# Embedding gathers of the last two batch chunks issued without waiting for earlier landings

## The chip, the cores and the metric

One core of a Trainium2 chip runs the whole program. The metric is the device time of one execution in microseconds (us), the median of several runs. Lower is better.

## What is computed

For each of 2048 rows, 39 ids pick one 64-wide row from each of 39 tables. Each picked row is summed to one number, all 741 pairs of these numbers are multiplied, 16 dense values are appended, and three dense layers follow.

```python
s = jnp.sum(e, axis=-1)                      # e: 2048 x 39 x 64, gathered rows
z = s[:, _ROW] * s[:, _COL]                  # 741 products
h = jnp.concatenate([z, dense_ctx], axis=1)
h = jnp.maximum(h @ W_top1 + b_top1, 0.0)    # 757 -> 512
h = jnp.maximum(h @ W_top2 + b_top2, 0.0)    # 512 -> 256
y = h @ W_top3                               # 256 -> 1
```

## The kernel before

The batch is worked in 4 chunks (c = 0 to 3) of 512 rows, each of 4 tiles (t = 0 to 3) of 128 rows. The 28 small tables are loaded whole, summed row by row, and looked up on TensorE with one-hot matrices (`hot` makes one on VectorE, `look` multiplies it with the summed table, `pick` on VectorE keeps the wanted column, `sum_lanes` collects a chunk's picks). Some of the 8 middle-sized tables are treated alike (`mid_hot`, `mid_look`, `mid_pick`): 1 of them in chunk 0, 4 in chunk 1, 5 in chunks 2 and 3. What is left of the middle tables ("a") and the 3 large tables ("b") are gathered row by row with indirect DMAs from GpSimd (POOL). One such gather fetches 128 rows of 256 bytes, one for each batch row of a tile. In chunks 2 and 3 each tile has 3 gathers of kind a and 3 of kind b, so that these two chunks have 48 of the 116 gathers.

GpSimd issues them in one fixed order: the a gathers of the chunk's four tiles (`fetch_a`, issued at L451), then the b gathers (`fetch_b`, L466). Ahead of each gather it waits until the gather issued two places before has landed: within a tile by L448 and L463, over the border of two tiles by `group_ahead_landed`. A tile of chunks 2 and 3 also waits at its start until the sum that last read its ring place is done (`a_summed`, `b_summed`; the ring has 8 places, so that it is the tile two chunks earlier). Each gather raises a semaphore of its tile by 16 when it has landed.

VectorE sums a landed tile with `sum_a` (L611) and `sum_b` (L617), splits the sums of a chunk (`split_a`, `split_b`), TensorE turns them (`turn_a`, L1203, `turn_b`, L1210), selects the factors (`sel`, L1235), VectorE multiplies them (`multiply`, L646) and splits the product (`z_low`, L652), and TensorE works layer 1 (`L1`, L1256 to L1260: three products for each of 6 row blocks and 4 column blocks), layer 2 (`L2`, L1276 to L1280) and `y` (L1288). The order on every engine is written out by hand, and chunks are interleaved: VectorE has `sum_a(2, t)` between the `hot` and `pick` steps of chunk 2 and the multiplications of chunk 1. The part of that order that the text speaks of is

```python
            sum_a(2, 2)
            pick(2, 2, G1)
            hot(2, 4)
            pick(2, 3, G0)
            hot(2, 5)
            hot(2, 6)
            sum_a(2, 3)
            pick(2, 4, G1)
            pick(2, 5, G0)
            h1_low(1, 0)
            pick(2, 6, G1)
```

and on TensorE `L1(1, 5, 0)`, `look(2, 4)`, `look(2, 5)`, `L1(1, 5, 1)`, `L1(1, 5, 2)`, `look(2, 6)`, `L1(1, 5, 3)`, `L2(1, 0, 0)`, `sum_lanes(2)`. `look(2, 6)` waits for `pick(2, 4)`, and `L2(1, 0, 0)` for `h1_low(1, 0)`. SyncE (SP) loads tables, and later the one-hot material: `load_shelves(3, 0..3)` each follow a `look` of chunk 2 (or the last of chunk 1), and `load_mid_shelves(3)`, `load_slots(3)` and `load_shelves(3, 4..6)` follow `mid_look(2, 3)`. They all move data on the same DMA engines as the gathers.

Of the kernel before, what the change touches and what calls it, by code (L numbers as in the profile page):

```python
# [93 lines left out]
HOTS = 8  # L94
ROW_RING = 2 * TILES
ZS, ZRING = 3, 4
SPREAD_FIELDS = {0: NE, 1: 4 * PER_GROUP}
SPREAD = [(c, f) for c in (0, 1) for f in list(range(SPREAD_FIELDS[c])) + list(range(NE, NE + SUMMED[c]))]
SLOT_SPREAD = 2
# [9 lines left out]
def build_tower(nc, ids_rows, ids_cols, dense_rows, early_tabs, mid_tabs, gathered, w1, w2, fconst, bconst, out):  # L109
    with ExitStack() as ctx:  # L110
# [140 lines left out]
        def spread_group(c, g):  # L251
            return c < 2 and g * PER_GROUP < SPREAD_FIELDS[c]

# [11 lines left out]
        def rows_a(c, x):  # L265
            return 16 * sum((NA - SUMMED[k] + 1 - x) // 2 for k in range(c % 2, c + 1, 2))

        def rows_b(c, x):
            return 16 * ((NB + 1 - x) // 2) * (c // 2 + 1)
# [150 lines left out]
        @block.gpsimd  # L420
        def _(pool):
            def group_ahead_landed(c, t, kind, j):
                n = c * TILES + t
                if t:
                    of, n = kind, n - 1
                elif kind == "b":
                    of, n = "a", n + TILES - 1
                else:
                    of, c, n = "b", c - 1, n - 1
                slot = n % ROW_RING  # L430
                if of == "a":
                    x = (NA - SUMMED[c] - 2 + j) % 2
                    pool.wait_ge(rows_a_in[slot][x], rows_a(c, x))
                else:
                    x = (NB - 2 + j) % 2
                    pool.wait_ge(rows_b_in[slot][x], rows_b(c, x))

            def fetch_a(c, t):
                n = c * TILES + t
                slot = n % ROW_RING  # L440
                if c == 1 and t == 0:
                    pool.wait_ge(w1_split, KCH - 1)
                if c >= 2:
                    pool.wait_ge(a_summed, n - ROW_RING + 1)
                for j in range(NA - SUMMED[c]):
                    i = SUMMED[c] + j
                    if j >= 2:
                        pool.wait_ge(rows_a_in[slot][j % 2], rows_a(c - 2, j % 2) + 16 * (j // 2))  # L448
                    elif n:
                        group_ahead_landed(c, t, "a", j)  # L450
                    pool.indirect_dma_start(rows[:, slot, i, :], None, gathered[i],  # L451
                                            bass.IndirectOffsetOnAxis(ap=idc[:, n, i:i + 1], axis=0)
                                            ).then_inc(rows_a_in[slot][j % 2], 16)

            def fetch_b(c, t):
                n = c * TILES + t
                slot = n % ROW_RING
                if c >= 2:
                    pool.wait_ge(b_summed, n - ROW_RING + 1)
                for j in range(NB):  # L460
                    i = NA + j
                    if j >= 2:
                        pool.wait_ge(rows_b_in[slot][j % 2], rows_b(c - 2, j % 2) + 16 * (j // 2))  # L463
                    else:
                        group_ahead_landed(c, t, "b", j)
                    pool.indirect_dma_start(rows[:, slot, i, :], None, gathered[i],  # L466
                                            bass.IndirectOffsetOnAxis(ap=idc[:, n, i:i + 1], axis=0)
                                            ).then_inc(rows_b_in[slot][j % 2], 16)

            pool.memset(tparts[:, :, :], 0.0)  # L470
            pool.memset(aparts[:, :, 0:ONE_ROW], 0.0)
            pool.memset(aparts[:, :, ONE_ROW:], 1.0)
            pool.memset(bparts[:, :, :, :], 0.0).then_inc(cleared, 1)
            pool.wait_ge(idc_in, 16)
            for c in range(CHUNKS):
                for t in range(TILES):
                    fetch_a(c, t)
                for t in range(TILES):
                    fetch_b(c, t)
# [1430 lines left out]
```

## Time and profile before

| | us |
|---|---|
| median of 3 runs (lowest to highest) | 271.08 (270.53 to 271.18) |
| span of the profiled execution, first to last instruction | 269.0 |
| TensorE busy in it | 193.9 |
| VectorE busy | 145.7 |
| GpSimd busy (nearly all of it issue of gathers) | 117.8 |
| ScalarE busy | 81.2 |

The span leaves out what lies ahead of the first and behind the last instruction. A busy share is an average over stages with different limits, so it is read stage by stage. The idle time that a row names stands ahead of its instruction, with what ended it behind the arrow. Clock shares are of TensorE's full 2.4 GHz.

### The profile page before, as it was taken

The numbers are of one execution on the slowest core, as the hardware profiler recorded it, in microseconds if no ns is written. First come the engines' busy times: TensorE is split into PE (matmuls) and PEld (weight loads), VectorE is DVE, ScalarE is ACT, GpSimd is POOL, SyncE is SP. The second block draws the span as 40 slices with busy tenths as digits, with TensorE's granted clock in tenths as the row PEclk, the third lists the DMA queues.
The fourth block names the chain that finished last, engine by engine and source line by source line (L and its number), as shares of the span: only waits on it lengthen the run. The fifth ranks groups of instructions, "written<-read, shape, count | busy, mean of one in ns | idle before, by whom it ended". The sixth has DMA issues, their size and how long they took to land.

```text
span 269.0 us, 4409 instructions
## 1 busy us (share of the span) xinstructions
PE 193.9 (72%) x1646; PEld 121.9 (45%) x1659; DVE 145.7 (54%) x384; ACT 81.2 (30%) x144; POOL 117.8 (44%) x124
## 2 busy tenths in 40 slices
PE   0677860688953845799983136959967999898995
PEld 0442410115740234465771024635744685576783
DVE  1132623985537457568940325958842799574440
ACT  0354681573003803006320002202420231353332
POOL 6234333777235263543411256647575236642000
PEclk9995975557995557979996558995995799999999
DMA  7989995112994926295899811341111781100000
GB/s 268 386 264 298 398 406 226 20 22 45 389 336 129 343 63 202 73 299 218 268 372 283 208 27 20 105 171 20 27 21 22 210 280 22 23 16 15 2 0 0
DMA packets 13557, 43.70 MB, mean 162 GB/s; under 512 B 3216, under 2 KB 4256, under 8 KB 13408
## 3 DMA queue, kind: packets, MB, share of 16 engines
q1 hardware_dynamic: 9392, 39.42, 41.7%
q0 software_dynamic: 3712, 3.81, 6.7%
q8 instruction: 13, 0.21, 0.3%
q10 hardware_dynamic: 432, 0.19, 0.3%
q14 instruction: 8, 0.07, 0.1%
HBM read 43.14 MB, written 0.27 MB: 161 GB/s over the span
## 4 chain that ended last, share of the span: by engine, by line
DMA 57%; PE 12%; issue 11%; POOL 10%; another core or an unknown queue 4%; DVE 4%; ACT 1%; POOLq 0%; DVEq 0%
DMA rows<-tab,idc 56%; POOL rows L451 7%; POOL rows L466 4%; PE ph L1256 3%; PE ph L1257 3%; PE ph L1260 3%; DMA idc<-ids_cols 1%; DVE z L646 1%; PE ph L1280 1%; PE ph L1276 1%; PE ph L1277 1%; ACT h L971 1%; DVE hots L564 1%; DVE picked L591 0%
## 5 line engine op out<-in xcount | busy, mean ns | idle before, releaser
L451 POOL DMA_INDIRECT rows<-tab,idc x68 | 69.3, 1019 | 74.6 <-DMA rows<-tab,idc 61.8
L466 POOL DMA_INDIRECT rows<-tab,idc x48 | 46.0, 959 | 51.6 <-DMA rows<-tab,idc 41.7
L1256 PE MATMUL ph<-z_hi,w_hi 126*128 126x512 f32 (+1 forms) x96 | 46.9, 488 | 4.6 <-DVE z L646 2.2
L1260 PE MATMUL ph<-z_lo,w_hi 126*128 126x512 f32 (+1 forms) x96 | 42.2, 440 | 7.4 <-DVE z_lo L652 7.4
L1257 PE MATMUL ph<-z_hi,w_lo 126*128 126x512 f32 (+1 forms) x96 | 41.4, 432 | 0.0
L1260 PEld LDWEIGHTS ph<-z_lo,w_hi 126*128 126x128 f32 (+1 forms) x96 | 20.4, 212 | 13.6 <-DVE z_lo L652 8.6
L1256 PEld LDWEIGHTS ph<-z_hi,w_hi 126*128 126x128 f32 (+1 forms) x96 | 20.4, 213 | 12.3 <-issue 6.0
L617 DVE TENSOR_REDUCE bsum<-rows 128x3 f32<-128x192 f32 x16 | 5.6, 352 | 36.4 <-DMA rows<-tab,idc 36.4
L564 DVE TENSOR_SCALAR hots<-hots,fc 125x2048 bf16<-125x2048 bf16 x28 | 20.8, 755 | 7.3 <-ACT hots L906 7.3
L611 DVE TENSOR_REDUCE asum<-rows 128x3 f32<-128x192 f32 (+2 forms) x16 | 6.8, 433 | 31.3 <-DMA rows<-tab,idc 31.3
L591 DVE SCALAR_TENSOR_TENSOR picked<-slot_b,fc,g 128x512 bf16<-128x512 bf16 x28 | 20.3, 741 | 5.3 <-PE g L1170 5.3
L1257 PEld LDWEIGHTS ph<-z_hi,w_lo 126*128 126x128 f32 (+1 forms) x96 | 20.7, 216 | 3.4
L963 ACT ACTIVATE h_hi<-ph 128x512 fp32r<-128x512 f32 x16 | 9.6, 598 | 41.7 <-PE ph L1260 27.8
L957 ACT CAST z_hi<-z 126x512 fp32r<-126x512 f32 (+1 forms) x24 | 14.8, 621 | 23.2 <-DVE z L646 21.7
L601 DVE SCALAR_TENSOR_TENSOR mid_picked<-bc,mid_slot,g 128x100 f32<-128x100 bf16 x60 | 15.2, 313 | 10.8 <-remote 8.7
L1170 PE MATMUL g<-hots,tparts 125*32 125x512 bf16 x112 | 12.1, 442 | 12.0 <-DVE picked L591 8.8
L1149 PE MATMUL ph<-stage,fc 128*32 128x96 f32 (+2 forms) x378 | 10.9, 265 | 10.0 <-DMA bc<-bconst 8.5
L906 ACT CAST hots<-s 128x512 bf16<-128x512 f32 x28 | 15.2, 591 | 8.4 <-PE s L1132 4.7
L652 DVE TENSOR_TENSOR z_lo<-z,z_hi 126x512 fp32r<-126x512 f32 (+1 forms) x24 | 16.2, 685 | 2.6 <-ACT z_hi L957 2.3
L1149 PE MATMUL g<-stage,fc 128*32 128x100 f32 x378 | 13.6, 280 | 5.3 <-issue 5.3
L646 DVE TENSOR_TENSOR z<-factors,s 126x512 f32<-126x512 f32 (+1 forms) x24 | 15.8, 680 | 2.4 <-PE s L1235 1.4
L906 ACT CAST hots<-g 128x512 bf16<-128x512 f32 x16 | 8.9, 587 | 22.8 <-PE g L1132 15.2
(88 smaller groups left out, 264.7 us busy)
## 6 DMA issues: line engine op xcount, KB each, us to landing
stage<-middle SPq DMA_DIRECT2D x17, 800.0 KB
hots<-shelf_scratch SPq DMA_DIRECT2D x17, 512.0 KB, 9.7
stage<-early SPq DMA_DIRECT2D x3, 768.0 KB
stage<-middle SPq DMA_DIRECT2D x3, 750.0 KB
stage<-early SPq DMA_DIRECT2D x3, 640.0 KB
rows<-tab,idc POOLq DMA_INDIRECT x116
slot_b<-slot_scratch SPq DMA_DIRECT2D x8, 224.0 KB, 12.2
stage<-early SPq DMA_DIRECT2D x3, 512.0 KB
```

The source lines that it names most:

```text
L451: pool.indirect_dma_start(rows[:, slot, i, :], None, gathered[i], bass.IndirectOffsetOnAxis(ap=idc[:, n, i:i + 1], axis=0)).then_inc(rows_ ...
L466: pool.indirect_dma_start(rows[:, slot, i, :], None, gathered[i], bass.IndirectOffsetOnAxis(ap=idc[:, n, i:i + 1], axis=0)).then_inc(rows_ ...
L564: dve.tensor_scalar(hots[0:SHELVES, u % HOTS, :, :], hots[0:SHELVES, u % HOTS, :, :], fc[0:SHELVES, C_PART:C_PART + 1], None, ALU.is_equal ...
L591: dve.scalar_tensor_tensor(out=picked[:, g, :], in0=slot_b[:, g, :], scalar=fc[:, j:j + 1], in1=bank[:, :], op0=ALU.is_equal, op1=ALU.mult ...
L601: dve.scalar_tensor_tensor(out=mid_picked[:, n % 2, i, :], in0=slots, scalar=mid_slot[:, c * TILES + t, i:i + 1], in1=bank[:, (i - a) * WM ...
L646: dve.tensor_tensor(z[0:KROWS[k], n % ZS, :], factors[0:KROWS[k], f, :], SEL_BANKS[(at - 1) % 2][0:KROWS[k], :], ALU.mult).then_inc(z_read ...
L652: dve.tensor_tensor(z_lo[0:KROWS[k], n % ZRING, :], z[0:KROWS[k], n % ZS, :], z_hi[0:KROWS[k], n % ZRING, :].bitcast(F32), ALU.subtract).t ...
L906: act.copy(to, bank[:, :]).then_inc(shelf_copied, 1)
L1149: mm = pe.matmul(bank[j * LANE:(j + 1) * LANE, 0:w], band, stage[:, q, (r * 4 + j) * w:(r * 4 + j + 1) * w], start=(x == 0), stop=(x == PA ...
L1256: pe.matmul(ph[m][:, :], hi, z_hi[0:n, zi, :], start=(k == 0), stop=False)
L1257: pe.matmul(ph[m][:, :], lo, z_hi[0:n, zi, :], start=False, stop=False)
L1260: mm = pe.matmul(ph[m][:, :], hi, z_lo[0:n, zi, :], start=False, stop=(k == KCH - 1))
```

## The change

For chunks 2 and 3 neither kind of gather waits for an earlier gather. The waits on `a_summed` and `b_summed` stay, and so do all waits of chunks 0 and 1.

```diff
+PACED = 2
@@ fetch_a
-                    if j >= 2:
+                    if c < PACED and j >= 2:
                         pool.wait_ge(rows_a_in[slot][j % 2], rows_a(c - 2, j % 2) + 16 * (j // 2))
-                    elif n:
+                    elif c < PACED and n:
                         group_ahead_landed(c, t, "a", j)
@@ fetch_b
-                    if j >= 2:
+                    if c < PACED and j >= 2:
                         pool.wait_ge(rows_b_in[slot][j % 2], rows_b(c - 2, j % 2) + 16 * (j // 2))
-                    else:
+                    elif c < PACED:
                         group_ahead_landed(c, t, "b", j)
```

## Rows read from the trace of the kernel before

**Rows 1.** The page: the span, and the chain that ended last, by line.

```profile
span 269.0 us, 4409 instructions
...
DMA rows<-tab,idc 56%; POOL rows L451 7%; POOL rows L466 4%; PE ph L1256 3%; PE ph L1257 3%; PE ph L1260 3%; DMA idc<-ids_cols 1%; DVE z L646 1%; PE ph L1280 1%; PE ph L1276 1%; PE ph L1277 1%; ACT h L971 1%; DVE hots L564 1%; DVE picked L591 0%
```

**Rows 2.** Groups of GpSimd's instructions, 161 to 246 us: busy, mean ns, idle before.

```profile
L451 POOL DMA_INDIRECT rows<-tab,idc x24 | 24.1, 1005 | 22.0 <-DMA rows<-tab,idc 15.6 <-issue 4.0 <-DVE asum L611 2.4
L466 POOL DMA_INDIRECT rows<-tab,idc x24 | 23.2, 965 | 15.1 <-issue 7.6 <-DMA rows<-tab,idc 7.5
```

**Rows 3.** Timeline of GpSimd: start, duration, instruction, idle before.

```profile
161.14 0.95 POOL L451 DMA_INDIRECT rows<-tab,idc  x1 [1.01 <-DMA rows<-tab,idc]
162.39 1.10 POOL L451 DMA_INDIRECT rows<-tab,idc  x1 [0.30 <-issue]
...
172.88 1.20 POOL L451 DMA_INDIRECT rows<-tab,idc  x1 [0.30 <-issue]
...
179.48 1.02 POOL L451 DMA_INDIRECT rows<-tab,idc  x1 [0.30 <-DMA rows<-tab,idc]
...
208.39 0.94 POOL L451 DMA_INDIRECT rows<-tab,idc  x1 [0.76 <-DMA rows<-tab,idc]
...
215.65 0.95 POOL L451 DMA_INDIRECT rows<-tab,idc  x1 [5.07 <-DMA rows<-tab,idc]
218.96 1.43 POOL L451 DMA_INDIRECT rows<-tab,idc  x1 [2.36 <-DVE asum L611]
...
243.59 0.94 POOL L466 DMA_INDIRECT rows<-tab,idc  x1 [0.42 <-DMA rows<-tab,idc]
```

**Rows 4.** Timeline of VectorE: sums of gathered tiles.

```profile
177.99 0.35 DVE L611 TENSOR_REDUCE asum<-rows 128x3 f32<-128x192 f32 x1 [3.37 <-DMA rows<-tab,idc]
...
182.09 0.35 DVE L611 TENSOR_REDUCE asum<-rows 128x3 f32<-128x192 f32 x1 [0.42 <-DMA rows<-tab,idc]
...
183.67 0.68 DVE L657 SCALAR_TENSOR_TENSOR h_lo<-ph,h_hi 128x512 fp32r<-128x512 f32 x1
...
230.89 0.35 DVE L617 TENSOR_REDUCE bsum<-rows 128x3 f32<-128x192 f32 x1 [1.43 <-DMA rows<-tab,idc]
...
246.06 0.35 DVE L617 TENSOR_REDUCE bsum<-rows 128x3 f32<-128x192 f32 x1 [3.17 <-DMA rows<-tab,idc]
```

**Rows 5.** Timeline of TensorE around the ends of chunks 1 and 2.

```profile
179.83 0.40 PE L1170 MATMUL g<-hots,tparts 125*32 125x512 bf16 x4 [1.85 <-DVE hots L564]
181.16 0.62 PE L1170 MATMUL g<-hots,tparts 125*32 125x512 bf16 x4 [0.93 <-DVE hots L564]
...
186.56 0.63 PE L1276 MATMUL ph<-h_hi,w_hi 128*128 128x512 f32 x1
...
232.04 0.82 PE L1185 MATMUL g<-picked,bc 128*32 128x512 bf16 x8 [0.92 <-DVE picked L591]
...
247.72 0.38 PE L1210 MATMUL g<-bc,bparts 128*69 128x128 bf16 x4 [0.58 <-DVE bparts L512]
```

**Rows 6.** Busy time by stretch: length, each engine, granted clock, DMA share, GB/s.

```profile
181.10:187.40 6.30, 6.24 (x20) 3.90 (x20) 5.00 (x9) 1.79 (x3) 4.08 (x5) 0.51 0.11 21
187.40:198.00 10.60, 10.59 (x86) 7.73 (x84) 9.48 (x33) 3.01 (x5) 6.85 (x8) 1.00 0.12 25
...
211.20:231.00 19.80, 19.17 (x140) 13.04 (x138) 16.52 (x54) 6.30 (x11) 8.32 (x8) 1.00 0.52 147
...
247.70:263.00 15.30, 15.28 (x69) 12.38 (x71) 6.63 (x10) 5.33 (x9) 0.00 (x0) 1.00 0.00 1
```

**Rows 7.** Timelines of SP and VectorE: the load for chunk 3 and its first reader.

```profile
207.66 0.32 SPq L334 DMA_DIRECT2D mid_hots<-shelf_scratch  x1
...
213.63 0.89 DVE L572 TENSOR_SCALAR mid_hots<-mid_hots,fc 125x2560 bf16<-125x2560 bf16 x1 [1.52 <-DMA mid_hots<-shelf_scratch]
```

**Rows 8.** The chain that ended last, in order of time: two of its pieces.

```profile
193.87 4.77 another core or an unknown queue
...
200.11 5.28 another core or an unknown queue
```

## Prediction

> **What bounds the kernel now.** I read the page's chain first: by line, 56% of the span is the landing of gathers, behind each of which GpSimd waits before it issues another [rows 1]. A chain that is drawn back through GpSimd does not say, though, that all of this would be saved. Chunks 0 and 1 keep their waits, and the chain reaches the first gather of chunk 2 only at 161.14 us [rows 3]. Nothing ahead of that can move. So the question is what the 48 gathers behind it hold up.
>
> The second view is GpSimd's groups in the stretch from 161 to 246 us: 24.1 + 23.2 us of issue and 22.0 + 15.1 us of idle time [rows 2]. The first gather starts at 161.14 and the last at 243.59 [rows 3]. Two gathers with nothing between them are 1.25 us apart (161.14 and 162.39 [rows 3]). 47 such steps are 58.8 us, so the last one would start near 219.9 instead of 243.59, some 24 us earlier. This is the gain of GpSimd, and not of the kernel.
>
> The third view, the one that decides, is what VectorE and TensorE do with the landed rows. TensorE is busy for 10.59 of 10.60 us from 187.4 to 198.0, for 19.17 of 19.80 from 211.2 to 231.0 and for 15.28 of 15.30 from 247.7 to 263.0, each time with the full clock granted [rows 6]. There an earlier gather is worth nothing. It is worth something only where TensorE stands idle, or runs at half clock, because a sum was late. The trace has three such places.
>
> **The change part by part.** (A) What is removed are up to three waits for a tile of three gathers, 16 tiles in all; no instruction that computes and no transfer is added or taken away. The wait for the ring place stays. It asks for sums of two chunks earlier, which I take as met: the last of them, of chunk 1, are done by about 162 us, and only the last b gathers of chunk 3 need these.
>
> (B) The end of chunk 1's layer 1. VectorE stands idle for 3.37 us ahead of `sum_a(2, 2)` at 177.99 and 0.42 us ahead of `sum_a(2, 3)` at 182.09 [rows 4]. The `pick` and `hot` steps queued behind it are late, so TensorE idles 1.85 us and 0.93 us ahead of `look(2, 4)` and `look(2, 5)` [rows 5]. After that it works from 181.1 to 187.4 with a granted clock of 0.51, its lower level of 1.2 GHz [rows 6]: 6.24 busy us that would be 3.1 at the full level. The first product of `L2(1, 0, 0)` starts at 186.56 [rows 5].
>
> Without the waits, the twelfth gather of chunk 2, the last that `sum_a(2, 3)` needs, goes out 11 steps of 1.25 us behind the first: 13.75 us after 161.14 is 174.9, or 174.2 if the first goes 0.71 earlier (its idle 1.01 less the 0.30 of an unhindered one [rows 3]). I take 174.5. Its landing is bounded by rows. One issued at 179.48 was summed at 182.09, 2.61 us later; one issued at 172.88, beside the loads of `load_shelves(3, 1..3)`, at 177.99, 5.11 us later [rows 3, 4]; one issued at 208.39, beside the larger loads, released GpSimd only at 215.65, after 7.26 us [rows 3]. Those shelf loads still run at 174.5, so I take 5.11 and keep 2.61 and 7.26 for the range. `sum_a(2, 3)` then starts at 179.6. The tile before it was issued 3.75 us earlier, ahead of most of the load, and I let it land in time for its sum, which VectorE reaches at 177.99 - 3.37 = 174.6.
>
> From `sum_a(2, 3)` to the end of `h1_low(1, 0)` VectorE takes 183.67 + 0.68 - 182.09 = 2.26 us [rows 4], so that ends at 181.9. TensorE, no longer idle and at the full clock, is there with `look(2, 4)` to `L1(1, 5, 3)` by about 181.1 (the 5.4 us from 181.16 to 186.56 [rows 5] halve to 2.7, and the start moves to about 178.4). So VectorE decides, and `L2(1, 0, 0)` starts at 181.9 instead of 186.56: **4.7 us**. What comes next is saturated [rows 6] and moves along whole. With a landing of 7.26 us `sum_a(2, 3)` starts at 181.8, TensorE has idled again and runs at the lower level, and I put the start of `L2(1, 0, 0)` at 184.4: 2.2 us is the low end. With 2.61 TensorE decides, at 181.1: 5.5 us is the high end.
>
> (C) The end of chunk 2. VectorE waits 1.43 us ahead of `sum_b(3, 0)` at 230.89 [rows 4], and `pick(3, 6)` stands behind it. TensorE idles 0.92 us for that pick [rows 5]: **0.9 us** off.
>
> (D) The last tile. `sum_b(3, 3)` at 246.06 waited 3.17 us [rows 4], but TensorE had layer 1 work meanwhile and idled only 0.58 us ahead of `turn_b(3)` at 247.72 [rows 5]: **0.6 us**. The remaining 2.6 us were never on the path.
>
> (E) What may be given back. GpSimd is moved past the loads of SP for chunk 3. `mid_hots` is asked for at 207.66, and its reader starts at 213.63 after 1.52 us of idle time [rows 7], so a later landing would hold up TensorE. In these 5.97 us GpSimd would issue five gathers instead of two. Three more of 32 KB beside the 640 KB of that load (shapes of the code) are worth 96/640 of 5.97: **0.9 us** lost. By bounds this is from 0 to another 5.97, if gathers get every second turn.
>
> Sum: 4.7 + 0.9 + 0.6 - 0.9 = 5.3 us, a span of 263.7 instead of 269.0 [rows 1]. The median of 271.08 lies 2.1 us above that span; I take that part as unchanged, hence **265.8 us**.
>
> **The rivals.** (1) More than this. The chain has two pieces of 4.77 and 5.28 us, from 193.87 and from 200.11, whose releaser the trace does not show [rows 8]; they start behind (B). I carry them unchanged. If they hang on when chunk 2 meets the gathers, up to 10.05 us more goes; half of it gives 260.8, three quarters 258.3. For it: GpSimd's traffic is the only thing that runs beside them. Against it: they are waits of ScalarE and VectorE for TensorE, not for rows.
>
> (2) Less: the landing under load is the 7.26 of rows 3 and the clock falls as before. Then (B) is 2.2, the sum 2.8, the time 268.3. For it: three gathers at once in a busy queue. Against it: the 7.26 was beside a larger load.
>
> (3) No change, because GpSimd does not get faster. One gather in [rows 3] took 1.43 us and not 0.95; at 1.43 + 0.30 each, 48 take 83.0 us, which is what they take now (161.14 to 244.5). The means of 1005 and 965 ns [rows 2] speak against it. The Trainium skill, DMA: Bandwidth & Descriptors, section SWDGE vs HWDGE vs iDMA, says that GpSimd writes the descriptors into SBUF, which VectorE locks it out of in its two-port mode; by that rule a denser VectorE stretches the gathers and the time stays 271.1. A wait for the ring place that is not met (the row at 218.96 names `asum` as releaser [rows 3]) would do the same there.
>
> (4) Slower, by one mechanism: the gathers take turns with the load of `mid_hots`. If its landing takes twice the 5.97 us [rows 7], 5.1 more than in (E), TensorE idles ahead of `mid_look(3, 0)` and its clock falls, as it did at 181 after less than 3 us of idle time; that stretch cost 3.1 us. The time is 265.8 + 5.1 + 3.1 = 274.0, and it turns slower than now once the landing is over 3.1 us later (5.3 + 0.9 - 3.1). For it: a gather beside those loads took 7.26 us instead of 2.61, so the two do slow each other. Against it: bytes, 96 KB to 640. The Trainium skill, same page, section Queues, rings and completion order, says that each DMA engine goes round the queues that have work, packet by packet; by that rule a gather queue that is never empty gets a turn each round whatever its bytes, which speaks against the change.
>
> **How the numbers follow.** Forecast 0.52, rival 1 0.16, rival 2 0.14, no change 0.08, slower 0.10. The forecast's own bounds: the high end of (B) with no loss in (E) gives 271.08 - 7.0 = 264.1, and the low end of (B) is rival 2. The range from 258.0 to 269.5 holds the forecast, rival 2 and three quarters of rival 1, about 0.8; outside are (3), (4) and the rest of (1). A measurement of this kernel can tell 0.3% from no change, 0.8 us. Faster: 0.52 + 0.16 + 0.14 = 0.82. Same 0.08, slower 0.10.
>
> **What would show it.** GpSimd's 48 gathers end near 220 us at 1.25 us each. `sum_a(2, 2)` has no idle time ahead of it, `sum_a(2, 3)` starts near 179.6, `L2(1, 0, 0)` near 181.9, and the clock stays full from 178 to 187. The idle times of 0.92 and 0.58 on TensorE are gone. The reader of `mid_hots` starts some 6 to 7 us behind the load's issue. I am wrong if a gather takes over 1.6 us to issue, if TensorE still idles near 180, or if chunk 3 starts at the lower clock.

## The result, and the profile after

The changed kernel takes **255.12 us** (median of 4 runs, 253.42 to 257.72); the kernel before took 270.80 (268.69 to 271.18, 4 runs) beside it. The ratio is 0.9394, with a 95% interval of [0.9321, 0.9467]. The gain is 15.7 us where 5.3 were forecast, and the time lies below the range, which ended at 258.0. Medians count all executions, ratios only those within 1.5% of the fastest of their kernel. All lines below are one further down than in the profile of before, since the change adds one.

The profiled execution of the changed kernel took 257.72 us, the longest of the four; its page gives the span and the chain by line, which answer to [rows 1]:

```profile
span 255.9 us, 4406 instructions
...
DMA rows<-tab,idc 55%; PE ph L1257 5%; POOL rows L452 5%; PE ph L1258 5%; PE ph L1261 5%; PE g L1196 3%; PE ph L1277 2%; PE ph L1281 2%; PE ph L1278 2%; PE s L1236 2%; POOL rows L467 1%; DMA idc<-ids_cols 1%; PE g L1171 1%; PE ph L1289 1%; PE g L1186 1%
```

The 55% are now the landings of chunks 0 and 1, but for one of chunk 2: 4.39 us from 169.10, ahead of `sum_a(2, 2)`. Behind it the chain runs through TensorE. GpSimd's groups from 158 to 222 us, beside [rows 2] (busy, mean ns, idle before; one gather of chunk 1 is among the 49):

```profile
L467 POOL DMA_INDIRECT rows<-tab,idc x25 | 25.2, 1008 | 7.7 <-issue 7.3 <-DMA rows<-tab,idc 0.4
L452 POOL DMA_INDIRECT rows<-tab,idc x24 | 23.5, 978 | 7.3 <-issue 7.3
```

The means are those of before; what is gone is the waiting for landings, 15.6 and 7.5 us. The timeline of VectorE, beside [rows 4] (start, duration, instruction, idle before): the last two a sums of chunk 2, the last b sum of chunk 2, the first a sum of chunk 3 and its first and last b sum.

```profile
173.51 0.35 DVE L612 TENSOR_REDUCE asum<-rows 128x3 f32<-128x192 f32 x1 [1.24 <-DMA rows<-tab,idc]
177.28 0.35 DVE L612 TENSOR_REDUCE asum<-rows 128x3 f32<-128x192 f32 x1
...
193.57 0.35 DVE L618 TENSOR_REDUCE bsum<-rows 128x3 f32<-128x192 f32 x1
200.91 0.35 DVE L612 TENSOR_REDUCE asum<-rows 128x3 f32<-128x192 f32 x1 [4.31 <-DMA rows<-tab,idc]
...
218.63 0.35 DVE L618 TENSOR_REDUCE bsum<-rows 128x3 f32<-128x192 f32 x1
...
231.04 0.35 DVE L618 TENSOR_REDUCE bsum<-rows 128x3 f32<-128x192 f32 x1
```

And TensorE's, beside [rows 5]: a `look` of chunk 2, `L2(1, 0, 0)`, `turn_a(2)`, `mid_look(3, 0)` and `turn_b(3)`.

```profile
176.66 0.40 PE L1171 MATMUL g<-hots,tparts 125*32 125x512 bf16 x4 [0.72 <-DVE hots L565]
...
179.71 0.45 PE L1277 MATMUL ph<-h_hi,w_hi 128*128 128x512 f32 x1
...
195.55 0.40 PE L1204 MATMUL g<-bc,aparts 128*128 128x128 bf16 x4
...
202.26 1.19 PE L1196 MATMUL g<-mparts,mid_hots 125*128 125x100 bf16 x15 [3.75 <-issue]
...
234.64 0.39 PE L1211 MATMUL g<-bc,bparts 128*69 128x128 bf16 x4
```

Busy time by stretch, beside [rows 6] (length, each engine, granted clock, DMA share, GB/s):

```profile
178.00:190.00 12.00, 12.00 (x82) 8.28 (x80) 12.00 (x33) 5.97 (x10) 9.26 (x10) 1.00 0.13 29
190.00:198.00 8.00, 7.99 (x78) 6.26 (x78) 6.14 (x39) 1.90 (x5) 5.93 (x7) 1.00 0.53 134
198.00:205.70 7.70, 3.96 (x36) 3.13 (x35) 4.33 (x16) 1.94 (x4) 5.87 (x6) 0.80 1.01 276
205.70:252.00 46.30, 46.30 (x264) 33.86 (x262) 28.58 (x80) 14.63 (x25) 11.87 (x12) 1.00 0.07 18
```

The stretch at half clock behind 181 us is gone, and with it nearly all idle time of TensorE behind 178 us, but for one new hole: from 198 to 205.7 TensorE is busy for 3.96 of 7.70 us, while the DMA engines are full. The first a rows of chunk 3 are late there. The mean granted clock of 0.80 is a mix of the two levels: it is 1.00 (2.4 GHz) up to 202.2 us, and 0.50 (1.2 GHz) from 203.5 to 205.7, behind 3.75 us of idle time.

Where the 13.0 us between these two profiles went is read from landmarks. The table gives the us from each landmark to the next, in the profile of before, in two further profiles of that same kernel (from the experiments below) and in the changed kernel's.

| stretch, up to the start of | before, the profile shown | before, second | before, third | changed |
|---|---|---|---|---|
| `sum_b(1, 3)`, from 0 | 161.66 | 161.50 | 162.84 | 160.09 |
| `L2(1, 0, 0)` | 24.90 | 25.16 | 24.83 | 19.62 |
| `y(1)` | 13.60 | 11.16 | 11.02 | 11.10 |
| `turn_a(2)` | 10.86 | 11.35 | 12.77 | 4.74 |
| `mid_look(3, 0)` | 3.59 | 6.20 | 5.84 | 6.71 |
| `turn_b(3)` | 33.11 | 35.91 | 35.66 | 32.38 |
| `y(3)` | 18.26 | 18.30 | 18.27 | 18.30 |
| start of `y(3)` | 265.98 | 269.58 | 271.23 | 252.94 |

The second line is part (B) of the forecast: 5.2 to 5.5 us. The large one is the fourth, from `y(1)` to `turn_a(2)`, 6.1 to 8.0 us, in which the forecast had nothing.

### The profile page after: what moved, and what is told of

Same layout as the page of the kernel before. It is cut to its first block, busy times and chain, and to the rows that moved or that the text cites. A ratio compares the mean times of both kernels' runs of the same rounds, so it can differ in the third digit from the quotient of the medians.

```text
span 255.9 us, 4406 instructions
## 1 busy us (share of the span) xinstructions
PE 188.4 (74%) x1659; PEld 119.5 (47%) x1659; DVE 145.3 (57%) x384; ACT 81.3 (32%) x144; POOL 118.1 (46%) x124
## 4 chain that ended last, share of the span: by engine, by line
DMA 56%; PE 28%; issue 7%; POOL 6%; DVE 1%; ACT 0%; POOLq 0%
DMA rows<-tab,idc 55%; PE ph L1257 5%; POOL rows L452 5%; PE ph L1258 5%; PE ph L1261 5%; PE g L1196 3%; PE ph L1277 2%; PE ph L1281 2%; PE ph L1278 2%; PE s L1236 2%; POOL rows L467 1%; DMA idc<-ids_cols 1%; PE g L1171 1%; PE ph L1289 1%; PE g L1186 1%
## 5 line engine op out<-in xcount | busy, mean ns | idle before, releaser
L1261 PE MATMUL ph<-z_lo,w_hi 126*128 126x512 f32 (+1 forms) x96 | 39.8, 415 | 11.0 <-DVE z_lo L653 11.0
L1257 PE MATMUL ph<-z_hi,w_hi 126*128 126x512 f32 (+1 forms) x96 | 44.6, 464 | 0.0
L1258 PE MATMUL ph<-z_hi,w_lo 126*128 126x512 f32 (+1 forms) x96 | 39.4, 410 | 0.0
L1261 PEld LDWEIGHTS ph<-z_lo,w_hi 126*128 126x128 f32 (+1 forms) x96 | 19.2, 200 | 16.3 <-DVE z_lo L653 11.9
L1257 PEld LDWEIGHTS ph<-z_hi,w_hi 126*128 126x128 f32 (+1 forms) x96 | 19.3, 201 | 7.2 <-issue 4.3
L1258 PEld LDWEIGHTS ph<-z_hi,w_lo 126*128 126x128 f32 (+1 forms) x96 | 19.4, 202 | 3.2
L1150 PE MATMUL ph<-stage,fc 128*32 128x96 f32 (+2 forms) x378 | 11.8, 279 | 10.4 <-DMA bc<-bconst 8.9
L1133 PE MATMUL g<-shelf_h,bc 128*128 128x512 bf16 x20 | 10.5, 569 | 9.8 <-DVE mid_picked L602 8.0
L1236 PE MATMUL s<-s,bc 96*126 96x512 bf16 (+2 forms) x32 | 13.7, 476 | 4.2 <-DVE z L647 4.2
L1150 PEld LDWEIGHTS ph<-stage,fc 128*32 128x32 f32 x378 | 9.3, 134 | 15.6 <-issue 12.8
```

Source lines behind the costliest of these rows:

```text
L1150: mm = pe.matmul(bank[j * LANE:(j + 1) * LANE, 0:w], band, stage[:, q, (r * 4 + j) * w:(r * 4 + j + 1) * w], start=(x == 0), stop=(x == PA ...
L1236: pe.matmul(SEL_BANKS[at % 2][0:n, :], bc[0:d, O_SEL + x * P:O_SEL + x * P + n], rhs, start=True, stop=True).then_inc(selected, 1)
L1257: pe.matmul(ph[m][:, :], hi, z_hi[0:n, zi, :], start=(k == 0), stop=False)
L1258: pe.matmul(ph[m][:, :], lo, z_hi[0:n, zi, :], start=False, stop=False)
L1261: mm = pe.matmul(ph[m][:, :], hi, z_lo[0:n, zi, :], start=False, stop=(k == KCH - 1))
```

## Experiments

Ratios are to the kernel before, run beside them; its median was 273.13 us beside the first four runs, 272.18 beside the next four and 274.02 beside the rest. `c` is the chunk in `fetch_a` and `fetch_b`. The first four runs bear on three theories of the 10 us that the forecast lacks: (1) the late signals of [rows 8] hang on chunk 2's late a sums; (2) they come from GpSimd's landing waits; (3) they are an accident of one execution.

**The kernel before once more**, unedited.

> The kernel before, unchanged, for a second trace of it. If the unexplained pieces of 4.8 and 5.3 us are a property of the kernel (theory 1: they hang on the late sums at 178 us and the low clock behind them; theory 2: on GpSimd's waits for landings), both expect a time of 270.8 within 1.5 us and again signals of TensorE that reach ScalarE and VectorE some 3 to 5 us late between 190 and 208 us, and TensorE at the lower clock for most of 200 to 211. If that was one execution's accident (theory 3), the time is the same or a few us less and the trace shows no such late signals.

273.53 us, ratio 0.9984 [0.9932, 1.0035], and no piece of the chain is without a releaser. Yet the execution is no shorter. The timelines of SP, VectorE and TensorE (sum_b(2, 3), sum_a(3, 0); turn_a(2), mid_look(3, 0)) show what stands there instead:

```profile
199.27 0.32 SPq L334 DMA_DIRECT2D mid_hots<-shelf_scratch  x1
```

```profile
207.91 0.35 DVE L617 TENSOR_REDUCE bsum<-rows 128x3 f32<-128x192 f32 x1 [6.62 <-DMA rows<-tab,idc]
214.12 0.35 DVE L611 TENSOR_REDUCE asum<-rows 128x3 f32<-128x192 f32 x1 [3.47 <-DMA rows<-tab,idc]
```

```profile
209.17 0.58 PE L1203 MATMUL g<-bc,aparts 128*128 128x128 bf16 x4 [6.45 <-DVE aparts L512]
...
215.37 0.84 PE L1195 MATMUL g<-mparts,mid_hots 125*128 125x100 bf16 x15 [1.14 <-issue]
```

SP's load for chunk 3 goes out at 199.27, not at 207.66 as in [rows 7], and the last b rows of chunk 2 are still under way. `sum_b(2, 3)` waits 6.62 us for them and TensorE 6.45. Theory 3 holds for the late signals, but the rest is not as the first profile has it.

**Parts of the change.** Each edit is in the four conditions of the waits: chunk 3 free alone (`c != 3`), only chunk 2's a gathers (`c != 2` in `fetch_a`), only chunk 2's b gathers (`c != 2` in `fetch_b`).

```diff
-                    if j >= 2:
+                    if c != 3 and j >= 2:
```

> Only chunk 3's 24 gathers are freed. Theory 1 (what was gained hangs on the a sums of chunk 2 at 178 to 182 us): TensorE still idles at 178 to 181, the late signals stay, the time is 268 to 270. Theory 2 (the late signals come from GpSimd's waits for landings, whose chunk 3 part begins at 199 us): half of the late signals go, 262 to 266.

266.75 us, ratio 0.9669 [0.9547, 0.979]. `sum_b(2, 3)` still waits 7.65 us and TensorE 7.66; behind that TensorE waits for no rows any more.

> Only the 12 a gathers of chunk 2 are freed. Theory 1: the idle time at 178 to 181 and the low clock behind it go, and with them the late signals: 255 to 259. Theory 2: only the 5 us of the idle time and the low clock go, the late signals stay: 264 to 267.

269.87 us, ratio 0.9876 [0.979, 0.9963]. (B) is gone (19.97 us up to `L2(1, 0, 0)`), and about half of it is given back: `sum_b(2, 3)` waits 4.83 us, `sum_a(3, 0)` 6.33, TensorE 4.20 and 4.69 behind them.

> Only the 12 b gathers of chunk 2 are freed; they start once the last a gather of the chunk is issued. Theory 1: nothing that TensorE waits for comes earlier, 269 to 271. Theory 2: with no landing waits from 181 to 197 us the late signals are gone, 259 to 263.

272.67 us (267.17 to 276.81), no clear difference. `sum_b(2, 3)` has no wait, and `sum_a(3, 0)` has 8.35 us in its place, TensorE 7.41.

Theory 1's numbers missed in all three. Theory 2's for chunk 3 alone (262 to 266) is met by the ratio, which makes it 264.1 of 273.13 us, and not by the median; for chunk 2's parts its numbers missed, and the late signals that it speaks of are in none of these profiles. What the profiles show is a wait that moves to the next gathers that are still paced. With chunk 2's a gathers free, the stretch from `y(1)` to `turn_a(2)` falls from 11.35 us in the second profile to 9.10, and the next, up to `mid_look(3, 0)`, grows from 6.20 to 9.07. With its b gathers free, the first falls to 4.75, and the next grows to 10.37. Hence theory 4, told with the next run, and its test by freeing chunk 2 whole (`c != 2` in both).

> The new gatherings of waits: the first four runs leave theory 4: when TensorE passes its look-ups for the last tile of chunk 2, SyncE issues chunk 3's load (some 3 MB, 12 us), and a gather that is still paced then takes 3.5 us instead of 1.25, so the last sum of chunk 2's b rows and the first of chunk 3's a rows each hold VectorE and TensorE up; only where both are free does the stall go, and parts alone move it. Here chunk 2 is free whole and chunk 3 is paced. Theory 4: the last b sum of chunk 2 waits under 1 us, the first a sum of chunk 3 waits 6 to 9 us (4.3 with chunk 3 free as well), 258 to 264 us. Rival (the parts add up: 3.3 for chunk 2's a and 0.5 for its b): 269 us, with several us of wait left at the last b sum of chunk 2.

262.26 us, ratio 0.9706 [0.9586, 0.9826], in theory 4's range of times. `sum_b(2, 3)` has no wait, and the stretch from `y(1)` to `turn_a(2)` takes 4.75 us, as in the changed kernel (4.74). `sum_a(3, 0)` waits 2.46 us, where theory 4 expected 6 to 9, and `sum_a(3, 1)` 3.25. Freed whole, chunk 2 is worth 9.9 us by the medians and 8.0 by the ratio. By the medians its parts are worth 3.3 and 0.5 us, but the four executions with the b gathers free lie 9.6 us apart, and the fastest of them is 6.0 us below the kernel before. So the profiles show where the wait goes, and the times do not show that the whole is worth more than its parts. With chunk 3 alone, 0.9706 x 0.9669 = 0.938, near the change's 0.9394.

**The load held back.** The kernel before, in SP's order:

```diff
+            sp.wait_ge(b_summed, 3 * TILES)
             load_mid_shelves(3)
```

> The kernel before with its landing waits, but SyncE holds chunk 3's load until the last b sum of chunk 2 is made. Theory 4 (the load is what stretches those gathers): the wait ahead of the last b sum of chunk 2 falls from 6.6 us to under 2, the turning of chunk 2's a rows comes 4 us sooner, and the load goes out 2 to 4 us later than at 199 and gives part of it back: 267 to 272 us. Rival (the gathers are late by their own pace, whatever the load does): the wait stays at 5 to 7 us, the load goes out at 208 or later, and the kernel gets slower, 277 us or more.

272.0 us, ratio 1.0006 [0.996, 1.0052]. VectorE's `sum_b(2, 3)` and `sum_a(3, 0)` in it:

```profile
202.02 0.35 DVE L618 TENSOR_REDUCE bsum<-rows 128x3 f32<-128x192 f32 x1 [1.31 <-DMA rows<-tab,idc]
...
213.38 0.35 DVE L612 TENSOR_REDUCE asum<-rows 128x3 f32<-128x192 f32 x1 [8.53 <-DMA rows<-tab,idc]
```

The load goes out at 202.40, and the wait ahead of `sum_b(2, 3)` falls from 6.62 to 1.31 us: it is the load beside them that makes these gathers late. `turn_a(2)` starts at 203.28, 5.9 us sooner than in the second profile, and nearly all of it is lost to `sum_a(3, 0)`, the next in line.

**The larger part of the load held in the changed kernel**, to fill its hole from 198 to 205.7 us:

```diff
+            sp.wait_ge(a_summed, 3 * TILES + 1)
             load_slots(3)
```

> The changed kernel, with the larger part of chunk 3's load (the slots and the last three shelves, 2.4 of 3 MB) held until VectorE has summed chunk 3's first a rows; the 640 KB that TensorE needs next go out as before. Theory 4 (those gathers land late because the load is beside them): the 4.3 us of wait ahead of that sum fall to under 1, TensorE's idle of 3.75 us ahead of chunk 3's first look-up goes to under 1.5, and the held loads still come in time: 252 to 254 us, or no clear difference if the later slots take it back. Rival (the gathers are late by their own pace): the wait stays at 4 us, the loads come late as well, 258 us or more.

255.12 us (254.04 to 257.15), ratio 0.9434 [0.9333, 0.9536], no clear difference from the change. In its profile the wait of 4.31 us is gone (`sum_a(3, 0)` starts at 198.35 without one), and the span is 252.5 us. So theory 4 is right on the wait, and a gather is late because of the load here too. The times don't show a gain; whether the hole of the one changed profile, the longest of its four runs, is in the others too stays open.

**More chunks free.** `PACED = 1`, and then `PACED = 0`, in place of `PACED = 2`:

> The changed kernel with chunk 1's gathers free as well (only chunk 0's are paced). In the changed kernel VectorE waits 20.7 us in all ahead of chunk 1's four b sums (9.1, 7.2, 2.6, 1.9), and TensorE 11.0 and 4.6 us behind them, with the last table loads and chunk 2's load beside the paced gathers. Theory 4 (a paced gather beside a load is the loss, wherever it is): these waits fall by half or more, 240 to 248 us. Rival (the pacing keeps the gathers from holding up the table loads, which chunk 1 needs first): the table sums before 140 us come later by as much, 254 us or more.

**228.0 us**, ratio 0.843 [0.8355, 0.8504]: theory 4's sign, but 12 us below its range. All of chunk 1's sums come without a wait.

> No gather of any chunk waits for a landing. The run that freed chunk 1 as well took 228.0 us; in it VectorE still waits for chunk 0's rows (7.3, 7.7, 1.2, 1.6 us ahead of the a sums, 3.6, 4.8 and 5.2 ahead of b sums) and TensorE idles 7.6, 8.7 and 3.2 us behind them. Theory 4 (a paced gather beside a load is the loss, wherever it is): 5 to 15 us less, 213 to 223 us. Rival (in the first 100 us the table loads set the end, with the DMA engines at a share of 1.0 between 20 and 40 us, and gathers let in all at once push them back): no gain or a loss, 227 us or more.

**199.74 us**, ratio 0.7305 [0.726, 0.735], 13 us below theory 4's range. Where these two gains beyond its numbers come from was not worked out. The page of this kernel: the span, TensorE's busy tenths and granted clock in 40 slices, the chain by engine, and GpSimd's two groups.

```profile
span 196.9 us, 4405 instructions
...
PE   0297889679997688999988999999979999999993
...
PEclk9999999855999999999999999999999999999999
...
PE 61%; DMA 19%; DVE 9%; ACT 5%; issue 4%; ACTq 0%; SPq 0%; DVEq 0%
...
L452 POOL DMA_INDIRECT rows<-tab,idc x68 | 67.9, 998 | 21.7 <-issue 20.4
L467 POOL DMA_INDIRECT rows<-tab,idc x48 | 49.3, 1027 | 14.6 <-issue 14.6
```

All 116 gathers go out back to back, TensorE is busy for 87% of the span with a mean granted clock of 0.974 (0.833 in the changed kernel), and the chain is TensorE's. The rival of pushed-back table loads is refuted: from 0 to 100 us the DMA engines move 328 GB/s, and 241 in the changed kernel. This version beats both kernels.

> Chunks 1 to 3 free, and the slots and last three shelves of chunk 3 held until VectorE has summed chunk 3's first a rows. With chunk 1 free no sum of chunks 2 and 3 waits for rows any more, so the hold has nothing to win. Theory 4: no clear difference from 228.0 us, 226 to 230. Rival (the load beside the gathers costs elsewhere too): 224 us or less.

229.64 us (227.26 to 231.94), ratio 0.8333 [0.8274, 0.8392]: no clear difference from 228.0, as theory 4 has it.

> Only chunk 1's gathers are free; those of chunks 0, 2 and 3 are paced as in the kernel before. Chunk 1 freed on top of the change took 27 us off. Theory 4 (each stretch loses what its own paced gathers lose beside its loads, and what is won early is kept or given back by the next stretch's paced gathers): chunk 1's end comes some 25 us sooner, but chunk 2's paced gathers can't follow at 3.5 us beside chunk 2's load, so a part is given back: 250 to 262 us. Rival (the stretches add up, as chunk 2 alone at 0.971 and chunk 3 alone at 0.967 multiply to 0.939, the ratio of the change): 272 less 27, 245 us or less.

257.01 us, ratio 0.9363 [0.9308, 0.9419], in theory 4's range; the rival's 245 or less is out. Chunk 1 is worth some 27 us on top of the change and 17 without it; `sum_a(2, 0)` waits 9.92 us there and `sum_b(2, 3)` 8.90.

**The kernel before a third time:**

> The kernel before once more, one look. The first profile of it had late signals of 4.8 and 5.3 us that ended its chain and the load of chunk 3 at 207.7 us; the second had none, the load at 199.3 us, and a wait of 6.6 us for the last b rows of chunk 2 in their place. If the second is the rule: no late signal, the load at 198 to 201 us, and a wait of 4 us or more at the last b sum of chunk 2. If the first is the rule: late signals of 4 us or more between 190 and 206 us, the load at 205 or later, and that sum without a wait.

276.0 us, one execution, and it is like the second profile: no piece without a releaser, the load at 200.15 us, 7.88 us of wait ahead of `sum_b(2, 3)`. In the chain, in order of time (start, length), two landings, one of a gather that went out 1.14 us ahead of that load, and one of a gather beside it:

```profile
199.01 2.40 DMA rows<-tab,idc
...
201.67 8.51 DMA rows<-tab,idc
```

```profile
210.20 0.35 DVE L617 TENSOR_REDUCE bsum<-rows 128x3 f32<-128x192 f32 x1 [7.88 <-DMA rows<-tab,idc]
```

## Why the prediction was wrong, point by point

**GpSimd (A): right.** 48 gathers from 158.93 to 220.04 us, 1.30 us apart in the mean (1.25 at best), at 978 and 1008 ns each. Rival 3 (stretched gathers, or a ring place that isn't free) is out; with all gathers free and VectorE busy for 74% of the span, the means are 998 and 1027 ns. The row at 218.96 [rows 3], which rival 3 took for a wait on the ring place, can't be one: that place asks for chunk 1's a sums, done by 132.3 us. By the code what was left to wait for there is the landing of the gather at 209.64.

**(B): right, slightly small.** Forecast 4.7 us, bounds 2.2 and 5.5; measured 5.28, 5.54 and 5.21 by the table. The landing of `sum_a(2, 3)`'s last gather was taken as 5.11 us. That gather goes out at 173.29 and the sum starts at 177.28 without a wait, so it was 3.99 at most. The clock stays full, as forecast. `sum_a(2, 2)`, which was to have no wait, still has 1.24 us.

**The step that failed: "The trace has three such places", and [rows 8] carried unchanged.** There is a fourth, and in two of the three profiles of before it is the largest: the end of chunk 2's sums. When TensorE has done `mid_look(2, 3)`, SP issues chunk 3's load, some 3 MB. In the second and third profile a gather under way beside it lands after 7.51 and 8.51 us instead of 2.40, and as only two are let out at a time, the last b rows of chunk 2 and the first a rows of chunk 3 trickle in. VectorE stops at `sum_b(2, 3)` for 6.62 or 7.88 us and TensorE with it. Freed, the last of chunk 2's gathers goes out 2.93 us before the load (GpSimd and SP in the changed kernel):

```profile
189.33 0.94 POOL L467 DMA_INDIRECT rows<-tab,idc  x1 [0.30 <-issue]
```

```profile
192.26 0.32 SPq L335 DMA_DIRECT2D mid_hots<-shelf_scratch  x1
```

The stretch to `turn_a(2)` falls from 11.35 to 4.74 us: 6.6 us without a term in the sum. That freeing chunk 2 alone gives the same 4.75, that freeing chunk 3 alone leaves 7.65 us of wait, and that holding the load cuts the wait to 1.31, shows the cause.

The profile that the prediction rests on hid this. Its two late signals held TensorE up just ahead of that place (2.5 us of the table's third line, 6.1 of the fourth, against the changed kernel), so the load went out at 207.66 and the b rows had landed: its timeline of VectorE has that sum without idle time:

```profile
208.97 0.35 DVE L617 TENSOR_REDUCE bsum<-rows 128x3 f32<-128x192 f32 x1
```

Its time was like the others' because one hold-up stood for the other: from `L2(1, 0, 0)` to `mid_look(3, 0)` the three profiles of before take 28.05, 28.71 and 29.63 us. So "unchanged" was right of the hold-up's length and wrong of its cause: without the late signals the time is the gathers'. The row with the price was there: the 7.26 us of the gather at 208.39 beside that load [rows 3]. It served as a bound for (B) and for rival 4, and the question which gathers stand there when the load comes earlier wasn't asked.

**(C) and (D): right in kind, small in size.** Forecast 1.5 us; the idle times of 0.92 and 0.58 are gone, and TensorE is busy for 46.30 of 46.30 us from 205.7. Against the second and third profile the stretch to `turn_b(3)` is 3.5 and 3.3 us shorter, against the first 0.73, the new hole's slow end included.

**(E): wrong in its mechanism, near in size by luck.** It let the gathers delay the load, 0.9 us lost. The two transfers of `mid_hots` land as before, though. The DMA issues of the second profile of before and of the changed one (KB, us to landing):

```profile
mid_hots<-shelf_scratch SPq DMA_DIRECT2D x1, 512.0 KB, 3.9
...
mid_hots<-shelf_scratch SPq DMA_DIRECT2D x1, 128.0 KB, 5.8
```

```profile
mid_hots<-shelf_scratch SPq DMA_DIRECT2D x1, 512.0 KB, 3.8
...
mid_hots<-shelf_scratch SPq DMA_DIRECT2D x1, 128.0 KB, 5.7
```

It is the gathers that are late. `sum_a(3, 0)` starts 7.83 us behind the last gather that it needs (issued at 193.08) and stands ahead of `mid_hot(3)` in VectorE's order. So the reader of `mid_hots` starts at 201.18, 8.92 us behind the load's issue, where 6 to 7 were forecast, and TensorE idles 3.75 us ahead of `mid_look(3, 0)`. Chunk 3 then does start at the lower clock, which the prediction had named as a sign of being wrong. The stretch costs 0.5 to 0.9 us more than with the like wait of the second and third profile of before (3.1 against the first profile, which had none). Rival 4 needed a load that lands later, and is out.

The Trainium skill, DMA: Bandwidth & Descriptors, section Queues, rings and completion order, has each DMA engine serve its queues in turn by packets. The rows agree as far as a gather beside the load is drawn out, 8.51 us against 2.40, but a cost of such turns to `mid_hots` does not show in them. The last three transfers of the load land after 10.7 us against 10.0 (medians of the same two profiles), so that a small delay there is not excluded.

**Rival 1** came nearest in time (258.3 to 260.8), by a mechanism that fails: freeing the a gathers alone removed (B) and brought 3.3 us, not 10. The late signals stood in 1 of the 14 profiles of this study, and what released them is not shown. That the pacing played a part in that one execution can't be excluded; that they are no standing cost of the kernel before is shown by two profiles without them.

Left over: chunk 1 ended 1.4 to 2.8 us sooner in the changed profile, with its own waits untouched. In the ten profiles with chunk 1 paced it ended between 159.55 and 162.84 us, up to 160.81 where chunk 2's a gathers are free and from 160.96 on where they are paced. These go out behind chunk 1's, so I know of no way for them to matter there; whether that is chance stays open. Against the second profile, the 16.6 us are the 6.6 of the missed step, 5.5 of (B), 3.5 of (C) and (D) and 1.4 of chunk 1, less 0.5 in (E).

## What to carry to other kernels

A wait for a landing costs little while a transfer is alone, and here three times as much and more once a bulk load ran beside it: price every such wait with the landing in its worst neighbourhood, and ask where that load falls if something ahead of it gets faster. A hold-up without a releaser in one profile is a reason to take a second profile before its surroundings are read as the rule. And a wait removed in part can move to the next paced transfer: with chunk 2's b gathers free, `sum_b(2, 3)` waited no more, and `sum_a(3, 0)` 8.35 us instead of 3.47.

## What was not expected of the hardware

A 32 KB gather that went out 1.14 us ahead of a load of some 3 MB landed after 2.40 us, and one beside that load after 8.51, while that load's first two transfers landed as fast with more gathers beside them (3.8 and 5.7 us) as with fewer (3.9 and 5.8). And more gathers in flight cost the kernel no time: with all 116 back to back the median landing was 5.2 us (2.9 in the changed kernel), and the kernel took 199.74 us, where two at a time took 274.02.
